# Attention heads: a turned group moved one unit forward, the masked units shifted, and exp's scale held in a register

## The diff under test

The order of the blocks changes so that the two units of diagonal blocks are units 4 and 5 in place of 3 and 4. TensorE turns a group after unit 2 in place of unit 3, and the row maxima after unit 2 in place of unit 1. ScalarE copies the turned group before exponential 3 in place of after exponential 4, and high part 2 and exponential 5 come before the group's high part. VectorE masks units 4 and 5. The exponential's scale is loaded once into a register of ScalarE and read from there in place of from a column in SBUF.

```diff
--- before.py
+++ after.py
@@ -38,10 +38,10 @@
 
 
 
-BLOCKS = [(0, t) for t in range(1, 8)] + [(6, 7)] + [(1, t) for t in range(2, 6)] + [(t, t) for t in range(8)] + \
-         [(2, t) for t in range(3, 7)] + [(1, 6), (1, 7), (5, 6), (5, 7)] + [(2, 7), (4, 5), (4, 6), (4, 7)] + \
-         [(3, t) for t in range(4, 8)]
-DIAGONAL = (3, 4)
+BLOCKS = [(0, t) for t in range(1, 8)] + [(6, 7)] + [(1, t) for t in range(2, 6)] + [(2, t) for t in range(3, 7)] + \
+         [(t, t) for t in range(8)] + \
+         [(1, 6), (1, 7), (5, 6), (5, 7)] + [(2, 7), (4, 5), (4, 6), (4, 7)] + [(3, t) for t in range(4, 8)]
+DIAGONAL = (4, 5)
 SLOT = {jt: n for n, jt in enumerate(BLOCKS)}
 UNIT = 4
 UNITS = len(BLOCKS) // UNIT
@@ -1184,7 +1184,7 @@
                     if c == 2:
                         wait(act, s_hid, n)
                     wait(act, s_lop, 2 * (CHUNKS * (n - 1) + c + 1))
-                act.activation(p32[:, 512 * u:512 * u + 512], src, ACT.Exp, scale=exp_scale[:]).then_inc(s_exp, 1)
+                act.activation(p32[:, 512 * u:512 * u + 512], src, ACT.Exp, scale=scale).then_inc(s_exp, 1)
 
             def high(n, h):
                 at, end = h * (CW // 2), min((h + 1) * (CW // 2), ACT_HIGH)
@@ -1194,6 +1194,10 @@
                 act.activation(p_h[:, n % 2, at:end], p32[:, at:end], ACT.Copy).then_inc(s_hi, 1)
 
             act.wait_ge(s_const, 7)
+
+            wait(act, s_up2, 1)
+            scale = act.alloc_register("exp_scale_bits")
+            act.reg_load(scale, exp_scale[0:1, 0:1].bitcast(I32))
             v_high(0)
             copy_rows(0)
 
@@ -1215,14 +1219,14 @@
                 high(n, 1)
                 if n + 1 < PAIRS:
                     copy_rows(n + 1)
+                if turned_group(n) is not None:
+                    group_out(*turned_group(n), turn[0])
                 exps(n, 3)
                 exps(n, 4)
+                high(n, 2)
+                exps(n, 5)
                 if high_group(n) is not None:
                     group_high(high_group(n))
-                if turned_group(n) is not None:
-                    group_out(*turned_group(n), turn[0])
-                high(n, 2)
-                exps(n, 5)
                 exps(n, 6)
                 high(n, 3)
                 exps(n, 7)
@@ -1329,12 +1333,13 @@
                 if n >= 2:
                     sum_parts(n - 2)
                 maxima(2, 4)
-                mask(n, 3)
-                maxima(4, 5)
                 if n + 1 < PAIRS:
                     rows_low(n + 1)
+                maxima(4, 5)
                 mask(n, 4)
-                maxima(5, NSEG)
+                maxima(5, 6)
+                mask(n, 5)
+                maxima(6, NSEG)
                 if n + 2 < PAIRS:
                     row_maxima(n + 2)
             high(LAST)
@@ -1466,9 +1471,9 @@
                         fill(filler, 1)
                     if u in LAST_FILL.get(n, {}):
                         last_chunks(*LAST_FILL[n][u])
-                    if u == 1 and n + 1 < PAIRS:
+                    if u == 2 and n + 1 < PAIRS:
                         transpose_max(n + 1)
-                    if u == 3 and turned_group(n) is not None:
+                    if u == 2 and turned_group(n) is not None:
                         transpose_group(*turned_group(n), turn[0], (s_c[0], n - 1))
                     if n >= 1:
                         for t in {5: (0, 1, 2), 6: (3,), 7: (4, 5), 8: (6, 7)}.get(u, ()):
```

## What the kernel has to compute

```python
# x: (2, 1024, 1024) f32; H = 32 heads of HD = 32
def _L0_attn_ref(x, wq, wk, wv, wo):
    q = (x @ wq).reshape(b, s, H, HD)
    k = (x @ wk).reshape(b, s, H, HD)
    v = (x @ wv).reshape(b, s, H, HD)
    q = _apply_rotary(q, cos, sin)
    k = _apply_rotary(k, cos, sin)
    scale = 1.0 / jnp.sqrt(jnp.float32(HD))
    scores = jnp.einsum('bqhd,bkhd->bhqk', q, k) * scale
    scores = jnp.where(causal[None, None], scores, jnp.finfo(scores.dtype).min)
    probs = jax.nn.softmax(scores, axis=-1)
    out = jnp.einsum('bhqk,bkhd->bqhd', probs, v).reshape(b, s, d)
    return out @ wo

xn = _layernorm(x, axis=-1)
w = _dequantize(W_q, scale, zero)
x = x + _L0_attn_ref(xn, ...) + jnp.einsum('bsi,oi->bso', xn, w)
```

## The kernel as it stood

| | |
|---|---|
| time, median of 3 | 1399.5 us |
| profiled execution: time, span | 1400.67 us, 1398.8 us |
| TensorE matmul busy | 1289.9 us (92%) |
| VectorE busy | 994.3 us (71%) |
| ScalarE busy | 837.2 us (60%) |
| GpSimd busy | 804.0 us (57%) |
| granted TensorE clock, mean | 0.995 of full speed |

### Its profile

The page is one execution under the profiler, slowest core; times in us unless marked ns, Lnnn a source line. Parts: engine busy times, 40 slices in busy tenths (PEclk is TensorE's granted clock), DMA queues, the critical chain, the costliest instruction groups (busy, mean ns, idle before and its releaser), DMA issues.

```text
span 1398.8 us, 29140 instructions
## 1 busy us (share of the span) xinstructions
PE 1289.9 (92%) x10944; PEld 702.1 (50%) x10944; DVE 994.3 (71%) x2270; ACT 837.2 (60%) x1327; POOL 804.0 (57%) x552
## 2 busy tenths in 40 slices
PE   3999999999999899999999999999999999999998
PEld 1444444444444345555555555555555555555544
DVE  7886688866556688777777777777777777777321
ACT  4555111022231188888887888888888888888610
POOL 0000232333334268887887887887887888888800
PEclk9999999999999999999999999999999999999999
DMA  8565956526446355574642323343453342321051
GB/s 298 213 146 131 237 180 196 151 76 211 140 149 204 97 64 69 80 120 70 110 142 84 107 86 92 110 138 96 131 171 100 119 132 84 85 85 58 29 169 53
DMA packets 149131, 175.45 MB, mean 125 GB/s; under 512 B 46080, under 2 KB 103424, under 8 KB 148992
## 3 DMA queue, kind: packets, MB, share of 16 engines
q1 hardware_dynamic: 131584, 156.81, 40.8%
q10 hardware_dynamic: 17408, 16.78, 3.7%
HBM read 113.38 MB, written 59.90 MB: 124 GB/s over the span
## 4 chain that ended last, share of the span: by engine, by line
PE 38%; DVE 28%; ACT 12%; issue 10%; POOL 8%; ACTq 3%; DMA 1%; POOLq 0%; SPq 0%; DVEq 0%
POOL arena L1100 7%; PE bank L1406 5%; PE bank L220 4%; PE bank L221 4%; DVE arena L1252 4%; PE bank L222 4%; PE bank L1407 4%; PE bank L1378 4%; ACT arena L1187 3%; DVE arena L861 3%; PE bank L1363 3%; ACTq L828 3%; DVE arena L1258 3%; DVE arena L1277 3%; PE bank L982 3%
## 5 line engine op out<-in xcount | busy, mean ns | idle before, releaser
L1100 POOL TENSOR_TENSOR arena<-arena 128x768 f16<-128x768 f32 x384 | 621.2, 1645 | 164.8 <-DVE arena L1277 138.2
L1249 DVE CUSTOM_DVE_ANT_0 bank<-bank,arena 128x128 f32<-128x128 f32 (+3 forms) x512 | 243.8, 504 | 161.0 <-PE bank L1363 160.9
L1187 ACT ACTIVATE arena<-bank,exp_scale 128x512 f32<-128x512 f32 x448 | 298.8, 682 | 74.3 <-PE bank L1378 69.1
L1194 ACT ACTIVATE arena<-arena 128x768 f16<-128x768 f32 (+1 forms) x320 | 248.1, 775 | 4.7
L220 PE MATMUL bank<-wslot,xnT_h 128*128 128x512 f16 x640 | 243.9, 381 | 2.7 <-DVE arena L1292 1.5
L222 PE MATMUL bank<-wslot,xnT_l 128*128 128x512 f16 x640 | 242.8, 379 | 0.0
L1378 PE MATMUL bank<-arena 98*128 98x128 f16 (+3 forms) x1152 | 220.9, 273 | 23.6 <-ACT arena L1187 20.3
L221 PE MATMUL bank<-wslot,xnT_h 128*128 128x512 f16 x640 | 242.7, 379 | 0.0
L1363 PE MATMUL bank<-arena 96*128 96x512 f16 (+3 forms) x768 | 220.5, 327 | 5.6 <-DVE arena L1252 5.6
L1406 PE MATMUL bank<-arena 128*128 128x65 f16 x2304 | 175.8, 194 | 39.6 <-ACT arena L1165 27.6
L1406 PEld LDWEIGHTS bank<-arena 128*128 128x128 f16 x2304 | 159.4, 96 | 80.0 <-issue 53.1
(11 more groups left out here) (114 smaller groups left out, 1706.6 us busy)
## 6 DMA issues: line engine op xcount, KB each, us to landing
arena<-v_scr SPq DMA_DIRECT2D x64, 130.0 KB, 2.5
arena<-in_L_attn_x SPq DMA_DIRECT2D x16, 512.0 KB, 7.5
q_scr<-arena ACTq DMA_DIRECT2D x64, 128.0 KB
k_scr<-arena ACTq DMA_DIRECT2D x64, 128.0 KB
w_scr<-arena SPq DMA_DIRECT2D x32, 256.0 KB, 2.2
arena<-q_scr SPq DMA_DIRECT2D x64, 128.0 KB, 2.5
arena<-k_scr SPq DMA_DIRECT2D x64, 128.0 KB, 2.4
wslot<-w_scr SPq DMA_DIRECT2D x16, 512.0 KB, 4.2
```

Of the source, the lines that this page charges most:

```text
L1100: nc.gpsimd.tensor_tensor(p_l[:, n % 2, cs], p32[:, cs], p_h[:, n % 2, cs], ALU.subtract).then_inc(s_lop, 1)
L1187: act.activation(p32[:, 512 * u:512 * u + 512], src, ACT.Exp, scale=exp_scale[:]).then_inc(s_exp, 1)
L1194: act.activation(p_h[:, n % 2, at:end], p32[:, at:end], ACT.Copy).then_inc(s_hi, 1)
L1249: nc.vector.tensor_tensor_reduce(src, src, later_keys[:, 512 - w:512], 1.0, -3.0e38, ALU.add, ALU.max, dst).then_inc(s_max, 1)
```

## On the chip

New time over old: 0.9562, so faster.

The kernel after takes 1337.88 us (median of four runs, 1337.09 to 1339.09) where the kernel before took 1399.24 us beside it: the ratio is 0.9562, 95% interval 0.9545 to 0.9579. The granted TensorE clock was 0.995 of full speed in the profiled execution before and 0.997 in the one after, so it does not explain the difference.

The account below looks back on a forecast made before the run. The prediction took TensorE to bound the attention stage. Its terms, 39.7 - 5 + 10 = 45 us, were lowered to 42 us for waits that move, so 1399.5 - 42 = 1357.5; it predicted 1357 us, range 1340 to 1383.

Parts of the forecast that it names:

- TensorE's waits bound the stage: Attention stage: TensorE is busy through nearly all of every slice, so only the rows where it stands still count.
- The wait for the copy of the turned group: TensorE waiting for ScalarE's copy of a turned group: 39.7 us in 29 waits, nearly all expected back.
- a new wait of unit 5 for exponential 3: Unit 5 would wait for exponential 3, now behind a 1.0 us copy on ScalarE: about 5 us lost.
- The masks' move: Masking units 4 and 5 frees exponential 3 and unit 7's release: 10 of 20.3 us of exponential waits gained.
- is worth little, as ScalarE isn't the bound: Scale in a register on ScalarE: adds one load, shortens exponentials at most, and adds nothing to the summed gain.
- the exponential would come down towards the copy's 606 ns: ScalarE's exponential from a bank, 682 ns, may fall towards the plain copy of the same shape, 606 ns, or stay.
- a busy share of nine tenths: ScalarE's nine exponentials and about 4.9 us of copies take some 11.1 us of a head of about 12.2.
- A little off for waits that move: Gain lowered from 45 to 42 us for waits that move, since ScalarE is busy over nine tenths of a head.
- The strongest way to slower: Register scale stops ScalarE before each of 576 exponentials, 0.2 us more each: ScalarE bounds, about 1415 us; slower 0.06.

## Review

### Why the prediction missed the time

The main cause of the measured 61 us: TensorE, which bounds the attention stage, stood still in every head for ScalarE or VectorE, and the new order takes most of these stalls out. By the distances between the starts of its matmuls it lost 5.2 us in a cycle of four heads before and 1.3 us after; 14 such cycles are 55 of the 61 us. By runs: with the turned group moved one unit forward (and the row maxima's transpose, exponential 5 and the group's high part in their new places) and nothing else the kernel took 1361.76 us (36.3 less), with the masks' move as well 1349.18 us (48.8 less), and the register brings the last 11.3 us to 1337.88 us. A plain head, one in which nothing of a group is copied or turned, takes 11.48 us after, with no stall at units 5 and 7.

- **That TensorE's waits bound the stage** was right. The matmuls are the same 10944 in a span 63.3 us shorter, and with the register alone ScalarE's 89 ns less per exponential gave 6 us, while its idle time before the exponentials rose from 74.3 to 93.6 us and from 59.6 to 84.6 us.
- **The wait for the copy of the turned group, 39.7 us, less 5 for a new wait of unit 5 for exponential 3.** Right as a mechanism: no wait before the products with v is left, by the starts of matmuls 3.07 us in four heads, 43 us in 14 cycles. The new wait is there in the second of two turning heads, 0.30 us each, so some 4 us; in the first it doesn't show, as TensorE is late there for another reason. That the group's move alone gave 36.3 us, close to 39.7 - 5, is a coincidence: the turning heads gained some 23 us of it, and some 12 us came from the heads in which ScalarE makes a group's high part, where nothing is turned and exponential 5 now comes first.
- **The masks' move, forecast as 10 of the 20.3 us of waits for exponentials.** This is the first step that failed, a term that was mis-sized. The masks' move alone gave 22.6 us. 14 waits of 1.04 us make most of the 20.3 us: unit 7 in the high-part heads waits for exponential 5 behind the group's high part, and either move alone removes the 0.80 us by which such a head was longer than a plain one. By the starts of matmuls all waits for exponential 5 lost 1.60 us in four heads, 22 us in 14 cycles, and all of it went. The forecast also put the stall of unit 5 for the mask of unit 3 at nothing. It lost 0.26 us in a plain and in a high-part head, 7 us in 14 cycles; the list of TensorE's matmul waits left it out, because the matmul before it has a modelled end later than the real one. The weight loads' waits for masks, 23.6 us in 53 waits, name it but overstate it (0.60 us where 0.26 were lost).
- **The register "is worth little, as ScalarE isn't the bound".** This is the second step that failed. That the exponential would come down towards the copy's 606 ns was right (588 ns), but a busy share of nine tenths says nothing on the stretch in which TensorE waits. The share itself was too high: the sum adds durations that overlap by 0.09 us where ScalarE's instructions follow each other at once. Alone the register gave 6 us. Behind the moves it gave 11.3 us, since with a column TensorE waited 0.22 us in a plain head for exponential 3 (a plain head was 11.71 us), and with the register that exponential was done before TensorE came. With nothing else changed the register took 89 to 90 ns off an exponential from a bank and 91 to 92 off one from SBUF. On the durations the Trainium skill, page "ScalarE: Activation LUTs", section "What ACT_TABLE_LOAD costs", says that each [128,1] pointer operand adds about 93 ns to an ACTIVATE; the trace agrees, with 682 - 593 = 89 ns from a bank and 722 - 630 = 92 ns from SBUF.
- **A little off for waits that move, 3 us.** Waits did move, and more of them, to a place that the forecast didn't name. VectorE's copy of a head's last high part (128 x 1152, 0.75 us by itself) meets GpSimd's subtraction for a group (128 x 1024, 2.12 us) in the first turning head. Before, the copy began 1.9 us into the subtraction and took 0.86 us. After, it begins 0.4 us into it and takes 2.35; the row maxima behind it are late and TensorE loses 0.99 us, 14 us in 14 cycles. With the subtraction cut to 32 columns the kernel took 1328.18 us, 9.7 us less (8 us by the ratios to the kernel before). In the six kernels with the whole subtraction the copy began 0.4 to 1.9 us into it and ended 0.6 us after its end each time, so it is held up and not slowed down. This is what the Trainium skill, page "SBUF — State Buffer", section "SBUF: two separate sides", calls an exclusive lock of the port pair that VectorE and GpSimd share: a GpSimd instruction or, on VectorE, one in a two-port mode or with two inputs in SBUF holds it for its whole length if it starts first. The times agree with that; which mode the copy ran in, no run here shows.

In sum, forecast: 39.7 - 5 + 10 + 0 for the mask + 0 for the register - 3 = 42 us. By the starts of matmuls in 14 cycles: 43 for the copy - 4 for exponential 3 + 22 for exponential 5 + 7 for the mask - 14 for the row maxima = 54 us, and the other 7 us lie in the heads outside these cycles. Two misses that raise the gain, 12 and 7 us, were in part made up for by one that lowers it, 11 us. The register has no term of its own in this second sum: its 11.3 us are mostly waits for exponential 3 that would stand there without it, and with the moves alone the time, 1349.18 us, lay inside the forecast range.

The strongest way to slower, a register that makes ScalarE stop before each exponential, has no sign in the trace: with the register alone the exponentials got shorter on average and so did a plain head, from 12.18 to 11.99 us. Its price didn't follow from its terms either: four heads of 12.9 us and three group copies of 1.0 us are 54.6 us where four heads took 52.1, which makes some 1437 us by its terms and not 1415.

### What to carry to other kernels

Where matmuls are pipelined, size TensorE's stalls by the distances between the starts of matmuls in one period of the steady state, and read the weight loads' waits too: short stalls are missing from the matmuls' idle times or too small in them, while the weight loads' waits name the releaser but can be longer than the time lost. Compare the gain by kind of head before a single run's total is taken for a term of the forecast, since a total can match for another reason. An engine at nine tenths can still set the pace in one stretch of a period, so follow the chain of instructions to the one that is waited for before a gain on that engine is called worthless. When the period gets shorter, look at what will newly run at the same time, above all a long GpSimd instruction beside a VectorE copy from SBUF to SBUF.

### What was not expected of the hardware

- The scale of an exponential of 128 x 512 read from a column in SBUF costs 89 to 92 ns more than one held in a register of ScalarE, of 682 ns (from a bank) and 722 ns (from SBUF).
- A VectorE copy of 128 x 1152 from f32 to f16 in SBUF, 0.75 us by itself, took 2.35 us when it began 0.4 us after a 2.12 us GpSimd subtraction, 0.86 us when it began 1.9 us after it, always ending 0.6 us after the subtraction, and 0.75 us again in every such head when that subtraction had 32 columns.
- Of TensorE's stalls of 0.26 and 0.40 us in a plain head the matmuls' idle times showed 0 and 0.24 us, and the weight loads' idle time showed 0.60 us for the first.
